# Attention product and its squares placed ahead of the weight transposes in a fused attention and mixture-of-experts kernel

## The chip, the core and the metric

The kernel runs on one core of a Trainium2 chip. The metric is device time in microseconds (us), the median of several executions. A profiled execution has a time of its own and a span, from its first to its last instruction; TensorE's granted clock is given as a share of full speed.

## The reference

The input x has 4 batches of 1024 tokens with 256 features, all in f32. First comes an attention over the features, not over the tokens:

```
xn = layernorm(x)
q, k, v = xn@Wq, xn@Wk, xn@Wv              # each (b, s, 256)
scores  = q^T k / sqrt(8)                  # (b, 256, 256), features by features
att     = (softmax(scores) v^T)^T @ Wo     # (b, s, 256)
x = x + layernorm(att)
```

Then a mixture of 16 experts, of which each token takes its best 4:

```
u = layernorm(x)
t = u * rsqrt(mean(u*u) + eps) * norm_w
logits = t @ gate_w.T + gate_b;  vals, idx = top_k(logits, 4);  gates = softmax(vals)
h = t @ w1[e].T + b1[e];  a = min(h[::2], 7);  b = clip(h[1::2], -7, 7)
y = (a * sigmoid(1.702 a) * (b + 1)) @ w2[e].T + b2[e]
x = x + layernorm(u + sum of gate * y over the 4 experts)
```

## The kernel before

The program has three phases. The **front** takes the batches one by one. The **steps** run each expert's two products over tiles of 256 routed rows. The **end** sums the results and normalizes. The change touches the front alone. The instruction streams of the engines are written out by hand, one block of code per engine, and each engine runs its own stream in order. Semaphores join them; no scheduler moves anything.

A batch is 8 tiles of 128 tokens (TB = 8), and the tile is the unit of nearly every operation. Instead of q, k and v, the front forms the Gram matrix of the normalized batch (`gram_of`, L840), turns the batch (L851), multiplies the Gram matrix from both sides (`scores_of`, L831), takes the softmax, and folds it with Wv and Wo into one 256 by 256 matrix, the mixer (`mixer_of`, L831). The attention output is then one product, `attend` (L874: 8 tiles, 32 matmuls in the trace), into PSUM banks 0 to 3. Of it the kernel needs each token's mean square, since Wo's columns are centred beforehand: ScalarE's `square` (L664) squares tile by tile with an accumulated sum and throws the squares themselves away into `square_out`. GpSimd raises variance plus eps to the power -1/2 (`power`, L490), VectorE adds the scaled output to X (`attention_added`, L1143), ScalarE takes the squares of the new X, GpSimd makes a second power, and VectorE writes the normalized u (`u_of`, L1159). TensorE turns u and multiplies it with the gate's weights (L887, L895), and VectorE chooses four experts and a row for every token.

`front(i)` works on batch i. Woven into it are three other streams:

- batch i+1's Gram matrix, scores, softmax and mixer;
- one quarter of the expert weights. They come through a ring of raw buffers by DMA (L362, L364), are turned by TensorE in 12 parts (`turn_weights`, L934, banks 6 and 7 in turn), and written to W as a high f16 part by ScalarE (`high_weights`, L650) and a low one by VectorE (`low_weights`, L1234). A part can be turned only when VectorE has done the part that had the same bank, and the turning of batch i+1 (L851) uses the same two banks, so it waits for parts 2 and 3;
- the rows of u of batches i-1 and i. ScalarE writes the high half of a tile into `stage` (`high_rows`, L596 to `stage`), VectorE the low half and the marks (`stage_rows`, L1220 to L1222), and GpSimd sends it to the experts' regions in HBM with four indirect DMAs (`scatter`, L507). `front(i)` sends tiles 2 to 7 of batch i-1 and then 0 and 1 of batch i.

GpSimd's order in a front, which has the two powers of batch i between scatters of batch i-1, is this:

```
if last_batch:
    scatter(i - 1, 1 - side, 2)
power(3 * i + 3)
if last_batch:
    scatter(i - 1, 1 - side, 3)
power(3 * i + 4)
if last_batch:
    for j in range(4, 7):
        scatter(i - 1, 1 - side, j)
if next_batch:
    power(3 * i + 5, 1)
```

A scatter waits for `staged` of its tile. After the last front GpSimd sends the remaining tiles 2 to 7 of batch 3, and the steps can load their first rows only when all rows have landed.

Of the kernel before, what the change touches and what calls it, by code (L numbers as in the profile page):

```python
# [6 lines left out]
ACT = mybir.ActivationFunctionType  # L7
# [21 lines left out]
def wait(engine, semaphore, value):  # L29

    if not isinstance(value, int) or value > 0:
        engine.wait_ge(semaphore, value)
# [21 lines left out]
def moe_block(nc, x, wq, wk, wv, wo, norm_w, gate_w, gate_b, w1, b1, w2, b2, out):  # L54
# [33 lines left out]
    with ExitStack() as ctx:  # L88
        def sb(name, shape, dt=F32):
            return ctx.enter_context(nc.sbuf_tensor(name, shape, dt))  # L90
# [57 lines left out]
        x_mean_neg = sb("x_mean_neg", [P, (B + 1) * TB])  # L148
        squares = sb("squares", [P, 2, TB])
        end_bias = sb("end_bias", [P, TB])  # L150
        square_out = sb("square_out", [P, 2, D], BF16)
        stage = sb("stage", [P, TB, ROW])
        raw1 = sb("raw1", [P, 2, C, O])
        raw2 = sb("raw2", [P, 2, C, D])
# [21 lines left out]
        passed = passed.bitcast(BF16)[:, 0:SPAN]  # L176
        xnT, gram, prod, mixer = (v.rearrange("p (c d) -> p c d", c=C) for v in (xnT, gram, prod, mixer))
        probs = gram
        uT = uT.rearrange("p (r n) -> p r n", r=2)

        def turn_of(side, j):
# [412 lines left out]
        def _(act):  # L594
# [47 lines left out]
            def high_weights(i, n):  # L642

                part_no, at = n % 3, i * (4 * WE) + n // 3 * WE
                act.wait_ge(w_turned, FILLS * i + n + 1)
                if part_no < C:
                    to, scale = W[:, bass.ds(at + part_no * O, O)], norm_scaled[:, part_no:part_no + 1]
                else:
                    to, scale = W[:, bass.ds(at + 2 * W1PART, W2PART)], W_SCALE
                act.activation(to, bank[6 + n % 2][:, :], ACT.Copy, scale=scale).then_inc(w_high, 1)  # L650

            def square(b, side, n):

                which, j = divmod(n, TB)
                if which == 0:
                    if j % 2 == 0:
                        act.wait_ge(att_done, TB // 2 * b + j // 2 + 1)
                    of, less = halves(j // 2)[j % 2], 0.0
                else:
                    act.wait_ge(x_added, TB * b + j + 1)  # L660
                    of, less = tile_x(b, j), x_mean_neg[:, bass.ds(b * TB + j, 1)]

                wait(act, squared, 2 * TB * b + n - 1)
                act.activation(square_out[:, n % 2, :], of, ACT.Square, bias=less,  # L664
                               accum_out=squares[:, which, j:j + 1]).then_inc(squared, 1)

            def front(i, side, next_batch=True, last_batch=True):
                def staging(j):
                    if last_batch:
                        high_rows(i - 1, 1 - side, j)  # L670

                high_weights(i, 0)
                high_weights(i, 1)
                staging(2)
                for j in range(TB):
                    square(i, side, j)
                staging(3)
                high_weights(i, 2)
                high_weights(i, 3)
                for j in range(TB):  # L680
                    square(i, side, TB + j)
                staging(4)
                if next_batch:
                    gram_out(i + 1)
                    for t in range(TB // 2):
                        turned_out(i + 1, t)
                    prod_out(2 * i + 3)
                staging(5)
                u_out(i, 0)
                u_out(i, 1)  # L690
                if next_batch:
                    exp_scores(i + 1)
                u_out(i, 2)
                u_out(i, 3)
                staging(6)
                high_weights(i, 4)
                high_weights(i, 5)
                staging(7)
                if next_batch:
                    prod_out(2 * i + 4)  # L700
                act.wait_ge(gate_in_ready, i + 1)
                act.activation(gate_e[:], gate_e[:], ACT.Exp).then_inc(gate_exp_done, 1)
                if next_batch:
                    mixer_out(i + 1)
                high_weights(i, 6)
                high_weights(i, 7)
                high_rows(i, side, 0)
                high_weights(i, 8)
                high_rows(i, side, 1)
                for n in range(9, FILLS):  # L710
                    high_weights(i, n)
# [49 lines left out]
                    high(s - FIRST, c - FIRST)  # L761


            act.activation(square_out[0:1, 0, 0:1], square_out[0:1, 1, 0:1], ACT.Sigmoid)
            for c in range(RING):
                step(0, c)
            with act.Fori(1, ROUNDS - 1) as m:
# [42 lines left out]
        def _(pe):  # L810
# [56 lines left out]
            def attend(b):  # L867

                pe.wait_ge(mixer_copied, b + 1)
                pe.wait_ge(xnT_copied, TB // 2 * (b + 1))  # L870
                wait(pe, counted, b)
                for j in range(TB):
                    for c in range(C):
                        last = pe.matmul(halves(j // 2)[j % 2], xnT[:, c, j * P:(j + 1) * P], mixer[:, c, :],  # L874
                                         start=(c == 0), stop=(c == C - 1))
                    if j % 2:
                        last.then_inc(att_done, 1)
# [40 lines left out]
            def turn_weights(i, n):  # L918

                part_no, r = n % 3, n // 3 % 2  # L920
                if part_no == 0:
                    pe.wait_ge(raw_loaded[r], i * 128 + n // 6 * 64 + 64)

                wait(pe, w_low, FILLS * i + n - 1)
                if n in (0, 4):
                    pe.wait_ge(xnT_copied, TB // 2 * (i + 1 if n == 0 or isinstance(i, int) and i == B - 1 else i + 2))
                to = bank[6 + n % 2]
                for c in range(2):
                    for q in range(C):
                        if part_no < C:  # L930
                            of = raw1[:, r, q, c * D + part_no * P:c * D + (part_no + 1) * P]
                        else:
                            of = raw2[:, r, q, c * P:(c + 1) * P]
                        last = pe.transpose(to[:, c * D + q * P:c * D + (q + 1) * P], of, ident[:, :])  # L934
                last.then_inc(w_turned, 1)

            def front(i, side, next_batch=True):
                turn_weights(i, 0)
                turn_weights(i, 1)
                attend(i)  # L940
                turn_weights(i, 2)
                turn_weights(i, 3)
                if next_batch:
                    gram_of(i + 1, side)
                    scores_of(i + 1)
                logits_of(i, side)
                turn_weights(i, 4)
                turn_weights(i, 5)
                if next_batch:
                    mixer_of(i + 1)  # L950
                ranks_of(i)
                for n in range(6, FILLS):
                    turn_weights(i, n)
# [113 lines left out]
        def _(dve):  # L1067
# [70 lines left out]
            def attention_added(b, n, meanwhile):  # L1138

                dve.wait_ge(squared, 2 * TB * b + TB)  # L1140
                power(squares[:, 0, :], 1.0 / D, n, meanwhile=meanwhile)
                for j in range(TB):
                    dve.scalar_tensor_tensor(out=tile_x(b, j), in0=halves(j // 2)[j % 2], scalar=rstd[:, j:j + 1],  # L1143
                                             in1=tile_x(b, j), op0=ALU.mult, op1=ALU.add).then_inc(x_added, 1)
# [92 lines left out]
            def front(i, side, next_batch=True, last_batch=True):  # L1237
                def fill(rows_of=None, weights_of=()):

                    if last_batch and rows_of is not None:  # L1240
                        stage_rows(i - 1, 1 - side, rows_of)
                    for n in weights_of:
                        low_weights(i, n)

                if next_batch:
                    norm_of(i + 1, side, 3 * i + 2)
                fill(2, (0, 1))
                attention_added(i, 3 * i + 3, lambda: fill(3, (2, 3)))
                u_of(i, side, 3 * i + 4, next_batch, lambda: fill(4))
                fill(5)  # L1250
                if next_batch:

                    softmax_of(i + 1, meanwhile=lambda: norm_stats(i + 2, 1 - side))
                fill(6)
                choose(i, lambda: fill(7, (4, 5)))
                gates_of(i)
                places_of(i, side)
                fill(None, (6,))
                stage_rows(i, side, 0)
                fill(None, (7, 8))  # L1260
                stage_rows(i, side, 1)
                fill(None, range(9, FILLS))
# [217 lines left out]
```

## Time and profile before

| | us |
|---|---|
| three executions: median (lowest, highest) | 667.31 (665.02, 674.26) |
| the profiled execution: its time | 667.96 |
| its span | 666.2 |
| first instruction to the landing of the last row | 277.5 |
| steps | about 332 to 597 |

Busy in the span: TensorE 529.1 us (79%), VectorE 480.2 (72%), GpSimd 449.2 (67%), ScalarE 313.4 (47%). Most of that is in the steps, where TensorE is at 9 tenths or more of each slice. In the front no engine is: the page's slices show TensorE between 2 and 9 tenths. The mean granted clock over the span is 0.885 of full speed. How to read the views further down: a timeline row has its start in us from the span's start, its duration, engine, line and tiles, and in brackets how long its engine had been idle before it and whose end it had waited for. A line that writes `area` writes one of several buffers in it (`turns`, `xnT`, `gram`, `probs`, `uT` and others).

### The profile page before, as it was taken

What the parts mean: (1) busy time and instruction counts of PE and PEld (TensorE: products, weight loads), DVE (VectorE), ACT (ScalarE), POOL (GpSimd) and SP (SyncE); (2) the same over time, 40 slices, a digit from 0 to 9 for tenths busy, and PEclk for the clock granted to TensorE, in tenths of its full rate; (3) what the DMA queues carried; (4) which work ended last, traced back from release to release, by engine and by line L of the source; (5) the groups of instructions that cost most, each with busy time, mean ns of one, the idle gap of its engine ahead of it and who ended that gap; (6) DMA issues with size and microseconds to landing.
All of it is one profiled execution on the core that took longest, in us unless ns stands there. A gap on an engine that the chain in (4) does not pass through costs nothing.

```text
span 666.2 us, 15525 instructions
## 1 busy us (share of the span) xinstructions
PE 529.1 (79%) x3923; PEld 454.7 (68%) x3924; DVE 480.2 (72%) x1286; ACT 313.4 (47%) x665; POOL 449.2 (67%) x364
## 2 busy tenths in 40 slices
PE   0889789689774540099999999999999999983973
PEld 0777667567663520088888888888888888872752
DVE  5236847947835660179989999999999999983675
ACT  1146346436345240035555555555555555554662
POOL 2001268768677677828878888888888878885773
PEclk9999779969766555589999999999999999996997
DMA  6991163453463357549998899998999899903783
GB/s 223 316 370 56 53 196 136 142 197 128 145 193 124 123 196 289 162 87 127 129 120 130 119 136 138 127 128 130 124 134 128 122 131 127 129 4 94 262 260 141
DMA packets 167524, 101.20 MB, mean 152 GB/s; under 512 B 118944, under 2 KB 153136, under 8 KB 167488
## 3 DMA queue, kind: packets, MB, share of 16 engines
q1 hardware_dynamic: 138592, 65.06, 41.1%
q0 software_dynamic: 28896, 35.70, 28.0%
q8 instruction: 17, 0.28, 0.2%
q14 instruction: 19, 0.16, 0.1%
HBM read 26.57 MB, written 57.18 MB: 126 GB/s over the span
## 4 chain that ended last, share of the span: by engine, by line
PE 55%; DVE 10%; SPq 9%; DMA 8%; issue 7%; POOL 7%; ACT 3%; DVEq 0%; ACTq 0%; POOLq 0%
PE bank L996 25%; PE bank L1009 13%; PE bank L874 5%; POOL expert_rows L507 5%; DMA W<-result_sums 4%; SPq L405 3%; PE bank L831 3%; PE bank L840 2%; PE bank L895 2%; DVE W L1234 2%; DMA raw<-in_L_ffn_w 2%; PE bank L934 2%; SPq L409 1%; SPq L401 1%; SPq L400 1%
## 5 line engine op out<-in xcount | busy, mean ns | idle before, releaser
L553 POOL DMA_INDIRECT result_sums<-area,marks x158 | 258.7, 1637 | 65.1 <-issue 29.2
L996 PE MATMUL bank<-area,W 128*128 128x256 f16 x1896 | 221.9, 274 | 37.2 <-DMA area<-expert_rows 37.2
L996 PEld LDWEIGHTS bank<-area,W 128*128 x1896 | 186.1, 98 | 60.9 <-issue 38.1
L507 POOL DMA_INDIRECT expert_rows<-stage,row_i x128 | 126.2, 986 | 59.1 <-issue 35.2
L1365 DVE TENSOR_SCALAR area<-bank,bias_ring 128x256 f32<-128x256 f32 x316 | 137.8, 477 | 18.5 <-PE bank L996 9.6
L1009 PE MATMUL bank<-W,area 128*128 x948 | 116.4, 273 | 1.3 <-ACT area L745 1.3
L1009 PEld LDWEIGHTS bank<-W,area 128*128 128x128 f16 x948 | 92.6, 98 | 12.6 <-issue 1.9
L745 ACT ACTIVATE area<-bank,marks 128x256 f32<-128x256 f32 x158 | 74.2, 473 | 43.3 <-PE bank L1009 41.3
L596 ACT ACTIVATE area<-area 128x512 f16<-128x512 f32 x79 | 49.8, 630 | 72.1 <-DVE area L1385 70.5
L735 ACT ACTIVATE area<-area 128x512 f32<-128x512 f32 x79 | 49.8, 630 | 61.9 <-DVE area L1365 61.2
L490 POOL TENSOR_TENSOR rstd_both<-var_eps,pow_half 128x8 f32<-128x8 f32 (+1 forms) x21 | 31.1, 1483 | 70.1 <-DVE var_eps L1105 60.3
L934 PE MATMUL bank<-ident,raw 128*128 128x128 f32 x192 | 40.2, 369 | 28.2 <-DVE W L1234 18.0
L1385 DVE SCALAR_TENSOR_TENSOR area<-area 128x512 f32<-128x512 f32 x79 | 54.7, 692 | 8.2
L1381 DVE SCALAR_TENSOR_TENSOR area<-area 128x512 f32<-128x512 f32 x79 | 54.7, 692 | 2.7
L934 PEld LDWEIGHTS bank<-ident,raw 128*128 128x128 f32 x192 | 30.9, 191 | 35.5 <-DVE W L1234 18.5
L1373 DVE TENSOR_TENSOR area<-area 128x512 f16<-128x512 f32 x79 | 53.9, 682 | 0.7 <-ACT area L596 0.7
L596 ACT ACTIVATE area<-bank 128x512 f32<-128x512 f32 x48 | 27.1, 597 | 51.7 <-PE bank L831 20.3
L650 ACT ACTIVATE W<-bank,norm_scaled 128x512 f16<-128x512 f32 x32 | 21.6, 688 | 31.6 <-PE bank L934 31.6
L576 POOL TENSOR_TENSOR W<-W 128x256 f32<-128x256 f32 x32 | 23.4, 756 | 15.4 <-DMA W<-result_sums 15.3
L874 PE MATMUL bank<-area 128*128 128x256 f32 x128 | 33.2, 425 | 0.0
L840 PE MATMUL bank<-area 128*128 128x256 f32 x128 | 30.4, 398 | 3.5 <-DVE area L1124 3.5
L874 PEld LDWEIGHTS bank<-area 128*128 128x128 f32 x128 | 27.7, 220 | 4.6
(157 smaller groups left out, 588.8 us busy)
## 6 DMA issues: line engine op xcount, KB each, us to landing
raw<-in_L_ffn_w SPq DMA_DIRECT2D x32, 256.0 KB, 3.4
result_sums<-zero_rows SPq DMA_DIRECT2D x2, 4096.0 KB, 21.2
W<-result_sums SPq DMA_DIRECT2D x32, 256.0 KB, 4.7
expert_rows<-zero_rows SPq DMA_DIRECT2D x17, 288.0 KB, 2.6
X<-in_L_attn_x SPq DMA_DIRECT2D x8, 512.0 KB, 5.2
raw<-in_L_ffn_w SPq DMA_DIRECT2D x32, 128.0 KB, 3.6
out<-W SPq DMA_DIRECT2D x8, 512.0 KB, 3.8
result_sums<-area,marks POOLq DMA_INDIRECT x158
```

The costliest lines, as they stand in the source:

```text
L507: pool.indirect_dma_start(rows, bass.IndirectOffsetOnAxis(ap=row_i[:, side, j * TOP + k:j * TOP + k + 1], axis=0), stage[:, j, :], None).t ...
L553: pool.indirect_dma_start(sums[c % 2], bass.IndirectOffsetOnAxis(ap=marks[:, c, h, 0:1].bitcast(U32), axis=0), y_t[:, c % RESULTS, h, :], ...
L596: return act.activation(to, of, ACT.Copy)
L745: act.activation(y_t[:, c % RESULTS, h, :], bank[4 + h][:, 0:D], ACT.Copy, scale=marks[:, c % RING, h, 1:2]).then_inc(y_ready, 1)
L874: last = pe.matmul(halves(j // 2)[j % 2], xnT[:, c, j * P:(j + 1) * P], mixer[:, c, :], start=(c == 0), stop=(c == C - 1))
L934: last = pe.transpose(to[:, c * D + q * P:c * D + (q + 1) * P], of, ident[:, :])
L996: last = pe.matmul(to, of, uT2[:, c % DATA, 2 * u_part + h, :], start=(n == 1), stop=(n == 3 * C))
L1009: last = pe.matmul(to, act_hl[:, c % 2, C * a_part + h, t * P:(t + 1) * P], W[:, bass.ds(at + (2 * W1PART + w_part * W2PART + h * D), D)], ...
L1365: last = dve.tensor_scalar(to[:, r, i * T:(i + 1) * T], h[:, i * T:(i + 1) * T], bias_ring[:, slot, C * k + i:C * k + i + 1], most * H_SCA ...
L1373: dve.tensor_tensor(act_hl[:, c % 2, C:2 * C].rearrange("p k t -> p (k t)"), b_t[:, c % 2, :], act_hl[:, c % 2, 0:C].rearrange("p k t -> p ...
L1381: dve.scalar_tensor_tensor(out=b_t[:, r, :], in0=b_t[:, r, :], scalar=(1.0 - LIMIT) * H_SCALE, in1=a_t[:, r, :], op0=ALU.max, op1=ALU.mult ...
L1385: dve.scalar_tensor_tensor(out=b_t[:, r, :], in0=b_t[:, r, :], scalar=A_SCALE / H_SCALE ** 2, in1=sig_t[:, r, :], op0=ALU.mult, op1=ALU.mu ...
```

## The change

TensorE's `front` runs `attend(i)` before `turn_weights(i, 0)` and `(i, 1)`, no longer behind them. ScalarE's `front` takes the 8 squares of the attention output first, then tile 2's high half, then the high parts of weights 0 and 1; the 8 squares of X come before tile 3's high half and weights 2 and 3, no longer behind them. VectorE asks for the first power and only then stages tile 2 and makes low parts 0 and 1 (before, these stood ahead of the wait for the squares). It asks for the second power and only then stages tile 3, makes low parts 2 and 3, and stages tile 4. GpSimd's code is not touched. The squares are written to 8 slots that lie over `uT`, in place of a buffer of 2 slots, and each waits for the square 8 before it in place of the one 2 before it.

```diff
--- before.py
+++ after.py
@@ -148,7 +148,6 @@
         x_mean_neg = sb("x_mean_neg", [P, (B + 1) * TB])
         squares = sb("squares", [P, 2, TB])
         end_bias = sb("end_bias", [P, TB])
-        square_out = sb("square_out", [P, 2, D], BF16)
         stage = sb("stage", [P, TB, ROW])
         raw1 = sb("raw1", [P, 2, C, O])
         raw2 = sb("raw2", [P, 2, C, D])
@@ -176,6 +175,7 @@
         passed = passed.bitcast(BF16)[:, 0:SPAN]
         xnT, gram, prod, mixer = (v.rearrange("p (c d) -> p c d", c=C) for v in (xnT, gram, prod, mixer))
         probs = gram
+        square_out = uT.bitcast(BF16).rearrange("p (j d) -> p j d", j=TB)
         uT = uT.rearrange("p (r n) -> p r n", r=2)
 
         def turn_of(side, j):
@@ -660,8 +660,8 @@
                     act.wait_ge(x_added, TB * b + j + 1)
                     of, less = tile_x(b, j), x_mean_neg[:, bass.ds(b * TB + j, 1)]
 
-                wait(act, squared, 2 * TB * b + n - 1)
-                act.activation(square_out[:, n % 2, :], of, ACT.Square, bias=less,
+                wait(act, squared, 2 * TB * b + n - TB + 1)
+                act.activation(square_out[:, j, :], of, ACT.Square, bias=less,
                                accum_out=squares[:, which, j:j + 1]).then_inc(squared, 1)
 
             def front(i, side, next_batch=True, last_batch=True):
@@ -669,16 +669,16 @@
                     if last_batch:
                         high_rows(i - 1, 1 - side, j)
 
+                for j in range(TB):
+                    square(i, side, j)
+                staging(2)
                 high_weights(i, 0)
                 high_weights(i, 1)
-                staging(2)
                 for j in range(TB):
-                    square(i, side, j)
+                    square(i, side, TB + j)
                 staging(3)
                 high_weights(i, 2)
                 high_weights(i, 3)
-                for j in range(TB):
-                    square(i, side, TB + j)
                 staging(4)
                 if next_batch:
                     gram_out(i + 1)
@@ -761,7 +761,7 @@
                     high(s - FIRST, c - FIRST)
 
 
-            act.activation(square_out[0:1, 0, 0:1], square_out[0:1, 1, 0:1], ACT.Sigmoid)
+            act.activation(square_out[0:1, TB - 1, 0:1], square_out[0:1, TB - 2, 0:1], ACT.Sigmoid)
             for c in range(RING):
                 step(0, c)
             with act.Fori(1, ROUNDS - 1) as m:
@@ -935,9 +935,9 @@
                 last.then_inc(w_turned, 1)
 
             def front(i, side, next_batch=True):
+                attend(i)
                 turn_weights(i, 0)
                 turn_weights(i, 1)
-                attend(i)
                 turn_weights(i, 2)
                 turn_weights(i, 3)
                 if next_batch:
@@ -1244,9 +1244,13 @@
 
                 if next_batch:
                     norm_of(i + 1, side, 3 * i + 2)
-                fill(2, (0, 1))
-                attention_added(i, 3 * i + 3, lambda: fill(3, (2, 3)))
-                u_of(i, side, 3 * i + 4, next_batch, lambda: fill(4))
+                attention_added(i, 3 * i + 3, lambda: fill(2, (0, 1)))
+
+                def fill_two():
+                    fill(3, (2, 3))
+                    fill(4)
+
+                u_of(i, side, 3 * i + 4, next_batch, fill_two)
                 fill(5)
                 if next_batch:
```

TensorE at the start of the program and of the first front. L831 `area,wvT` is the end of the mixer, L934 turns weights (8 matmuls are two parts), L874 is `attend`, L840 the Gram matrix of the next batch:

```order
 L831 MATMUL bank<-wos,area 128x256 x4
 L831 MATMUL bank<-area,wvT 128x256 x4
-L934 MATMUL bank<-ident,raw 128x128 x8
 L874 MATMUL bank<-area 128x256 x16
-L934 MATMUL bank<-ident,raw 128x128 x8
+L934 MATMUL bank<-ident,raw 128x128 x16
 L840 MATMUL bank<-area 128x256 x16
 L851 MATMUL bank<-ident,area 128x128 x16
```

All four parts of the weights now stand between `attend` and the Gram matrix; before, two of them stood ahead of `attend`.

VectorE in the front of batch 1, from `norm_of` (L1124) to the adding to X (L1143) and the second request for a power (L1150). L1105 asks for the first power, L1220 to L1222 stage a tile of rows, L1234 are low parts:

```order
 L1124 TENSOR_SCALAR area<-X,mv,rstd_both 128x256 x8
-L1220 TENSOR_TENSOR stage<-area,stage 128x256
-L1221 COPY stage<-token 128x16
-L1222 COPY stage<-dense 128x16
-L1234 SCALAR_TENSOR_TENSOR W<-bank,norm_scaled,W 128x512 x2
 L1105 TENSOR_SCALAR var_eps<-squares 128x8
 L1220 TENSOR_TENSOR stage<-area,stage 128x256
 L1221 COPY stage<-token 128x16
 L1222 COPY stage<-dense 128x16
-L1234 SCALAR_TENSOR_TENSOR W<-bank,W 128x512
-L1234 SCALAR_TENSOR_TENSOR W<-bank,norm_scaled,W 128x512
+L1234 SCALAR_TENSOR_TENSOR W<-bank,norm_scaled,W 128x512 x2
```

Tile 2's staging stood ahead of the request L1105 and now stands behind it; the staging that stood behind it (tile 3's) has gone behind the second request L1150. 

GpSimd in the same front, the same in both kernels. L507 x4 is the scatter of one tile, L490 is a power:

```order
22 L507 DMA expert_rows<-stage,row_i 73984x288 x4
23 L490 TENSOR_TENSOR rstd_both<-var_eps,pow_half 128x8
24 L507 DMA expert_rows<-stage,row_i 73984x288 x4
25 L490 TENSOR_TENSOR rstd_both<-var_eps,pow_half 128x8
26 L507 DMA expert_rows<-stage,row_i 73984x288 x12
27 L490 TENSOR_TENSOR rstd_both<-var_eps,pow_half 128x8
```

Nothing moved here: tile 2's scatter, first power, tile 3's scatter, second power, tiles 4 to 6, third power.

## Rows read from the trace of the kernel before

**Rows 1.** Chain of waits, 38 to 140 us: start, us, what.
```profile
41.31 6.99 PE bank L874 x32
49.17 6.92 PE bank L840 x32
...
84.06 3.66 DMA raw<-in_L_ffn_w
...
87.75 1.97 PE bank L934 x8
89.72 8.41 PE bank L874 x32
```

**Rows 2.** Chain of waits, whole span: batches 2 and 3, last rows.
```profile
140.03 8.85 PE bank L874 x32
...
192.57 8.19 PE bank L874 x32
...
275.01 2.45 DMA expert_rows<-stage,row_i
```

**Rows 3.** Timeline, TensorE's last weight part before batches 1, 2, 3.
```profile
83.72 1.12 PE L934 MATMUL bank<-ident,raw 128*128 128x128 f32 x4 [0.24 <-DVE W L1234]
...
134.22 1.12 PE L934 MATMUL bank<-ident,raw 128*128 128x128 f32 x4 [0.27 <-DVE W L1234]
...
186.24 1.11 PE L934 MATMUL bank<-ident,raw 128*128 128x128 f32 x4 [0.68 <-DVE W L1234]
```

**Rows 4.** Timeline, batch 1, around the first power.
```profile
92.30 0.96 POOL L507 DMA_INDIRECT expert_rows<-stage,row_i  x1 [0.81 <-DVE stage L1222]
...
99.03 0.17 DVE L1105 TENSOR_SCALAR var_eps<-squares 128x8 f32<-128x8 f32 x1 [6.35 <-ACT square_out L664]
...
99.29 1.67 POOL L490 TENSOR_TENSOR rstd_both<-var_eps,pow_half 128x8 f32<-128x8 f32 x1 [2.23 <-DVE var_eps L1105]
...
99.77 0.16 DVE L1222 COPY stage<-dense 128x16 f32<-128x16 f32 x1
...
101.11 3.21 DVE L1143 SCALAR_TENSOR_TENSOR X<-bank,rstd_both,X 128x256 f32<-128x256 f32 x8
```

**Rows 5.** Timeline, batch 1, around the second power.
```profile
105.69 0.28 DVE L1150 TENSOR_SCALAR var_eps<-squares 128x8 f32<-128x8 f32 x1 [1.37 <-ACT square_out L664]
...
106.05 1.90 POOL L490 TENSOR_TENSOR rstd_both<-var_eps,pow_half 128x8 f32<-128x8 f32 x1
...
106.42 0.16 DVE L1222 COPY stage<-dense 128x16 f32<-128x16 f32 x1
...
108.34 2.86 DVE L1159 TENSOR_SCALAR area<-X,x_mean,rstd_both 128x256 f32<-128x256 f32 x8 [1.75 <-PE bank L851]
...
112.68 0.69 DVE L1129 TENSOR_REDUCE row_max<-bank 128x2 f32<-128x512 f32 x1 [0.97 <-PE bank L831]
```

**Rows 6.** Timeline, batch 1, the third power and its request.
```profile
117.21 0.16 DVE L1105 TENSOR_SCALAR var_eps<-mv 128x8 f32<-128x8 f32 x1
...
124.23 1.85 POOL L490 TENSOR_TENSOR rstd_both<-var_eps,pow_half 128x8 f32<-128x8 f32 x1
```

**Rows 7.** Groups by line, 0 to 277 us: scatters, high and low parts.
```profile
L507 POOL DMA_INDIRECT expert_rows<-stage,row_i x128 | 126.2, 986 | 59.1 <-issue 35.2 <-DVE stage L1222 23.8
...
L1234 DVE SCALAR_TENSOR_TENSOR W<-bank,norm_scaled,W 128x512 f16<-128x512 f32 x32 | 23.5, 745 | 6.4 <-ACT W L650 5.7
...
L650 ACT ACTIVATE W<-bank,norm_scaled 128x512 f16<-128x512 f32 x32 | 21.6, 688 | 31.6 <-PE bank L934 31.6
```

**Rows 8.** Timeline, batch 3: adding to X, then u.
```profile
203.73 3.21 DVE L1143 SCALAR_TENSOR_TENSOR X<-bank,rstd_both,X 128x256 f32<-128x256 f32 x8
...
210.60 2.70 DVE L1159 TENSOR_SCALAR area<-X,x_mean,rstd_both 128x256 f32<-128x256 f32 x8 [1.40 <-POOL rstd_both L490]
```

**Rows 9.** Windows, TensorE: turning u and logits, batches 1, 3 (window, busy, clock).
```profile
112.30:118.30 6.00, 5.75 (x51) 1.00 0.31 121
211.40:221.70 10.30, 10.30 (x49) 0.50 0.30 114
```

## The prediction

> **What bounds the kernel now.** The chain of waits comes first. From 332 us on it is matmuls of the expert steps, which the change does not touch. Ahead of them it ends at 275.01 us with the last scatter of rows, landed at 277.5 [rows 2]. So what counts is when the front has fed GpSimd. The chain inside the front is read next: at the head of batch 1 it goes through the landing of raw weights (84.06 to 87.72), two turned weight parts (1.97 us) and `attend` (8.41) [rows 1]. TensorE had finished the last part of the batch before at 84.84 [rows 3], and everything `attend` itself needs was there, since nothing but the weight parts ahead of it waited for the DMA. `attend` starts 4.9 us later than it could (89.72 - 84.84), in batch 2 4.7 (140.03 - 135.34), in batch 3 5.2 (192.57 - 187.35) [rows 1 to 3]. This is the time the change can reach.
>
> The third view is GpSimd's timeline around the powers. The first power starts 0.3 us after its request (99.03, 99.29), because tile 2's scatter is over by then; VectorE adds to X at 101.11, 2.1 after the request [rows 4]. The second is asked at 105.69 and starts at 106.05, with no idle time ahead of it: tile 3's scatter has only just ended [rows 5]. The third is asked at 117.21 and starts at 124.23, behind tile 6's scatter [rows 6]. GpSimd's queue is in order and a power doesn't overtake a scatter, not even one that is itself waiting.
>
> **The change part by part.**
>
> *`attend` first.* Gain 4.9, 4.7 and 5.2 us in batches 1 to 3. After idle or thin stretches `attend` took 8.4, 8.9 and 8.2 us, against 6.99 in batch 0 [rows 1, 2]. TensorE enters it from the same thin weight parts as now (1.12 us for four matmuls, twice as long as at full clock), so I keep each batch's duration; a slower start costs up to some 1.4 more (8.41 - 6.99), which goes into the range. The weight parts lose nothing: their raw data land under `attend`. The Trainium skill, Perfetto Trace Analysis, section Optimization Strategies, asks to keep TensorE as highly utilized as possible. By that rule alone the sum would end here, 14.8 us below today, at 652.5; by the rows of GpSimd it goes on.
>
> *First power.* Now VectorE asks, then stages tile 2, and GpSimd must send tile 2 before it makes the power. The staging behind the request takes what tile 3's staging there takes today: 99.03 to 99.93, 0.9 us, ScalarE's high half included [rows 4]. The first scatter starts 0.81 after it [rows 4]. Four scatters at 0.99 with 0.3 of issue between (35.2 us over 117 such gaps in the page's waits; 126.2 over 128 for the work [rows 7]) occupy GpSimd for 4 x 0.99 + 3 x 0.3 = 4.85 us. The power behind a scatter takes 1.90 [rows 5], and VectorE starts 0.15 later. Request to adding: 0.9 + 0.81 + 4.85 + 1.9 + 0.15 = 8.6 us instead of 2.1, **+6.5** in batches 1, 2 and 3. GpSimd is free in time: in batch 1 its older scatters end 0.8 before 92.30. Batch 0 has no rows to send.
>
> *Second power.* The same with tile 3: staged 0.9 after the request (105.69 to 106.58 for tile 4 today), then 0.81, 4.85, 1.9 and 0.15: u starts 8.6 after the request. Today it is 108.34 - 105.69 = 2.65, set by the turning of batch i+1 [rows 5]. **+5.95** in batches 1 and 2. In batch 3, whose request comes 4.58 after 203.73 (as 105.69 after 101.11), it is 210.60 - 208.31 = 2.3 [rows 8, 4, 5], so **+6.3**.
>
> *Behind u.* Softmax follows u and one staged tile on VectorE. Today row_max starts 4.34 after u's start and has waited for the scores [rows 5]; with u so late the scores are there first, and it starts after 2.86 for u and between 0 and 0.9 for the staging, so 0.5 to 1.4 sooner relative to u: **-0.9** in batches 1 and 2. The gate's product follows u in the same way. In batch 3 nothing is regained.
>
> *Weight parts 0 to 3.* In batch 0 all four stand between `attend` and the Gram matrix. Part 2 needs the bank of part 0, whose high part now follows the squares: squares end 0.9 after `attend` ends, high 0.69, low 0.75 [rows 7], then part 2 0.5, low 1 done at 3.1, part 3 0.5: the Gram matrix starts 3.6 after `attend` instead of 0.87 (49.17 - 48.30) [rows 1]. `attend` starts 0 to 0.3 sooner. u and scores wait for this: **+2.5**. In batches 1 and 2 the Gram matrix (7 us) is hidden under the power's wait. Parts 2 and 3 get their low halves only behind the second request, about 1.8 us behind it, then come the turning of batch i+1 (16 matmuls, at most 3.9 us at 1.97 for 8 [rows 1]) and the scores, which today end 4.3 after the turning (108.34, 112.68) [rows 5]: 10.0 us in all, within the 8.6 + 3.4 after which VectorE reaches row_max.
>
> *Eight slots for the squares.* The wait for the square two before is met whenever a square is issued, since they finish in order. Nothing, between 0 and -0.3.
>
> *After batch 3* GpSimd's 24 last scatters and the steps follow at their present pace, so the shift is passed on whole. The chip time of the raw loads and row paddings moves along with it.
>
> **Sum.** Batch 0 +2.5; batch 1 -4.9 + 6.5 + 5.95 - 0.9 = +6.65; batch 2 -4.7 + 6.5 + 5.95 - 0.9 = +6.85; batch 3 -5.2 + 6.5 + 6.3 = +7.6. Together +23.6, and 667.96 for the profiled execution gives 691.6. That execution lay 0.65 above the median of the three shown, so I predict **691**, +3.6%. A measurement of this kernel tells about 2% from no change.
>
> **Rivals.**
>
> *The powers are not held.* Then the 14.8 us ahead of `attend` come back: 652.5 at best, and with batch 0's 2.5 and the Gram matrix later by 2.7 in two batches some 660. It decides if staging were ready before the request or if a power passed a waiting scatter; rows 6 and the unchanged GpSimd order speak against it. Chance 0.03.
>
> *The second hold is covered.* If something else sets u and softmax anyway, only first powers and batch 0 count: 2.5 + 1.6 + 1.8 + 1.3 = 7.2, 674.5. For it: u waits for TensorE today, not for the power [rows 5]. Against: 1.75 us of idle there cannot hide 6. Chance 0.06.
>
> *The clock drops too.* In batches 1 and 2 TensorE would idle some 5 us between the end of the Gram matrix (3.6 + 7 after `attend`) and part 2's low half (0.9 + 8.6 + 4.6 + 1.8 after it). After its long wait in batch 3 the granted clock was 0.50, that is 1.2 GHz, through the whole of the u turning and logits, 10.3 us against 6 at full clock [rows 9]. At that clock the scores take some 3.2 longer (their matmuls are some three quarters of the 4.3), which brings the 10.0 above to 13.2, 1.2 beyond the cover, and the logits take 4.3 longer: up to 5.5 per batch. With 2 in batch 0's Gram matrix and 1.4 for each `attend` that is 17 in all: half of it to the whole above the forecast, 699 to 708. The Trainium skill, TensorE: Matmul & The Clock Gate, section Loop structure matters more than you think, says that long waits between matmul bursts make TensorE run slow; rows 9 agree. Chance 0.14.
>
> Forecast: 0.77, with a range of its own from 685 (staging and release shorter, clock kinder) to 698. The range for 8 in 10 takes in the nearer part of the clock case: **684 to 700**. Slower by over 2% (above 680.7): 0.77 + 0.14 = 0.91. Within 2%: 0.06 and part of the first rival, 0.07. Faster by over 2%: 0.02.
>
> **What would show it.** In batch 1 of the changed profile `attend` begins with no wait for raw weights, within 0.3 us of the last part. The first power starts right behind four scatters, about 6.5 us after its request, the second likewise. GpSimd's idle time before L507 is put down to the staging L1222 more than today. The last scatter is issued near 298 us instead of 275. Wrong would be a power less than 3 us after its request in batches 1 to 3, or row_max waiting for the scores there, or a front that ends less than 15 us later.

## The result and the profile after

The changed kernel takes 688.58 us in the median of four executions (684.08 to 693.55), against 667.16 (665.02 to 674.26) for the kernel before. The ratio is 1.0323, with a 95% interval of 1.027 to 1.0375: the change makes the kernel 3.2% slower. The prediction was 691, with a range of 684 to 700. The profiled execution is the longest of the four: span 691.8 us, clock 0.870. Ratios and intervals, here and below, leave out executions more than 1.5% above the fastest of their kernel; the medians do not. Each group of experiments has executions of its own of the kernel before (medians of 663.5 to 666.9 us), so kernels of different groups are set side by side by their ratios.

The timeline of batch 1 in the kernel after shows the gain and the loss. Columns are as in [rows 3] to [rows 5]: start, duration, engine, line, tiles, and in brackets the idle time ahead and whose end it waited for.

```profile
92.45 1.11 PE L934 MATMUL bank<-ident,raw 128*128 128x128 f32 x4 [0.71 <-DVE W L1234]
93.36 8.35 PE L874 MATMUL bank<-area 128*128 128x256 f32 x32
...
102.62 0.17 DVE L1105 TENSOR_SCALAR var_eps<-squares 128x8 f32<-128x8 f32 x1 [5.12 <-ACT area L664]
...
103.34 0.17 DVE L1222 COPY stage<-dense 128x16 f32<-128x16 f32 x1
...
104.32 0.96 POOL L507 DMA_INDIRECT expert_rows<-stage,row_i  x1 [4.10 <-DVE stage L1222]
...
109.09 1.69 POOL L490 TENSOR_TENSOR rstd_both<-var_eps,pow_half 128x8 f32<-128x8 f32 x1
...
110.82 3.23 DVE L1143 SCALAR_TENSOR_TENSOR X<-bank,rstd_both,X 128x256 f32<-128x256 f32 x8 [5.91 <-POOL rstd_both L490]
```

The first two rows are the gain: `attend` (L874) follows the last weight part at once, where it came 4.9 us after it before [rows 1, 3]. The rest is the loss. The request for the first power is at 102.62 and tile 2 is staged at 103.51. GpSimd, idle for 4.10 us, then sends the tile's four scatters, and only at 109.09 makes the power. VectorE adds to X at 110.82, 8.20 us after the request; before it was 2.08 [rows 4]. The bracket of L1143 says where the time went: 5.91 us of idle time that ended with GpSimd's power.

The second power repeats it:

```profile
115.41 0.17 DVE L1150 TENSOR_SCALAR var_eps<-squares 128x8 f32<-128x8 f32 x1 [1.36 <-ACT area L664]
...
122.00 1.67 POOL L490 TENSOR_TENSOR rstd_both<-var_eps,pow_half 128x8 f32<-128x8 f32 x1
...
123.70 2.70 DVE L1159 TENSOR_SCALAR area<-X,x_mean,rstd_both 128x256 f32<-128x256 f32 x8 [5.54 <-POOL rstd_both L490]
...
126.82 0.68 DVE L1129 TENSOR_REDUCE row_max<-bank 128x2 f32<-128x512 f32 x1
```

From request to u it is 8.29 us instead of 2.65 [rows 5], and row_max starts 3.12 after u with no wait for the scores, where it took 4.34. GpSimd's waits add it up: before, its 128 scatters had 59.1 us of idle time ahead of them, 23.8 of it put down to the staging [rows 7]; after, it is this (groups by line, 0 to 300 us).

```profile
L507 POOL DMA_INDIRECT expert_rows<-stage,row_i x128 | 126.0, 984 | 84.2 <-DVE stage L1222 51.2 <-issue 33.0
```

The scatters cost the same (984 ns each, 986 before). GpSimd waits 27.4 us longer for its rows. The last scatter starts at 299.80 us, against 275.01 [rows 2]. The steps behind it are as long as before: their 1896 matmuls of L996 take 274 ns each in both pages and start from 282.4 to 592.7 us before, 307.2 to 616.6 after. (The "about 332" in the table of the kernel before is where the chain of waits reaches TensorE, not where the steps begin.)

### The profile page after: what moved, and what is told of

The parts are those of the page before. It is cut to its first block, busy times and chain, and to the rows that moved or that the text cites. A ratio compares the mean times of both kernels' runs of the same rounds, so it can differ in the third digit from the quotient of the medians.

```text
span 691.8 us, 15522 instructions
## 1 busy us (share of the span) xinstructions
PE 539.8 (78%) x3923; PEld 460.4 (67%) x3924; DVE 481.2 (70%) x1286; ACT 312.7 (45%) x665; POOL 449.4 (65%) x364
## 4 chain that ended last, share of the span: by engine, by line
PE 55%; DVE 10%; POOL 10%; issue 7%; DMA 7%; SPq 6%; ACT 4%; DVEq 0%; ACTq 0%; POOLq 0%
PE bank L996 26%; PE bank L1009 13%; POOL expert_rows L507 7%; PE bank L874 5%; DMA W<-result_sums 4%; PE bank L831 3%; PE bank L840 2%; PE bank L895 2%; PE bank L934 2%; POOL rstd_both L490 2%; SPq L405 2%; DVE W L1234 2%; ACT area L664 2%; POOL W L576 1%; DMA area<-expert_rows 1%
## 5 line engine op out<-in xcount | busy, mean ns | idle before, releaser
L553 POOL DMA_INDIRECT result_sums<-area,marks x158 | 259.4, 1642 | 65.4 <-ACT area L745 31.6
L996 PE MATMUL bank<-area,W 128*128 128x256 f16 x1896 | 221.4, 274 | 37.0 <-DMA area<-expert_rows 37.0
L996 PEld LDWEIGHTS bank<-area,W 128*128 x1896 | 186.1, 98 | 60.1 <-issue 37.5
L507 POOL DMA_INDIRECT expert_rows<-stage,row_i x128 | 126.0, 984 | 84.2 <-DVE stage L1222 51.2
L490 POOL TENSOR_TENSOR rstd_both<-var_eps,pow_half 128x8 f32<-128x8 f32 (+1 forms) x21 | 30.4, 1449 | 70.0 <-DVE var_eps L1105 61.0
L934 PE MATMUL bank<-ident,raw 128*128 128x128 f32 x192 | 39.1, 357 | 24.2 <-DVE W L1234 23.1
L934 PEld LDWEIGHTS bank<-ident,raw 128*128 128x128 f32 x192 | 29.4, 185 | 31.8 <-DVE W L1234 25.8
L840 PE MATMUL bank<-area 128*128 128x256 f32 x128 | 32.4, 418 | 3.5 <-DVE area L1124 3.5
L874 PE MATMUL bank<-area 128*128 128x256 f32 x128 | 34.0, 431 | 0.7 <-ACT area L596 0.7
L874 PEld LDWEIGHTS bank<-area 128*128 128x128 f32 x128 | 28.2, 224 | 6.1 <-ACT area L596 1.4
L840 PEld LDWEIGHTS bank<-area 128*128 128x128 f32 x128 | 26.9, 213 | 7.9 <-issue 3.6
```

Of the source, the lines that this page charges most:

```text
L507: pool.indirect_dma_start(rows, bass.IndirectOffsetOnAxis(ap=row_i[:, side, j * TOP + k:j * TOP + k + 1], axis=0), stage[:, j, :], None).t ...
L553: pool.indirect_dma_start(sums[c % 2], bass.IndirectOffsetOnAxis(ap=marks[:, c, h, 0:1].bitcast(U32), axis=0), y_t[:, c % RESULTS, h, :], ...
L840: last = pe.matmul(halves(4)[h], turn_of(side, j)[:, h * P:(h + 1) * P], turn_of(side, j), start=(j == 0), stop=(j == TB - 1))
L996: last = pe.matmul(to, of, uT2[:, c % DATA, 2 * u_part + h, :], start=(n == 1), stop=(n == 3 * C))
```

## The experiments

Theory A: each power is held on GpSimd behind the scatter of a tile whose staging the change puts behind the request for that power. Theory B, the rival: the reordering leaves TensorE idle in new places and its clock low, and this costs the time.

**Powers ahead of the scatters in the changed kernel.** The edit on GpSimd:

```diff
-                if last_batch:
-                    scatter(i - 1, 1 - side, 2)
                 power(3 * i + 3)
                 if last_batch:
-                    scatter(i - 1, 1 - side, 3)
+                    scatter(i - 1, 1 - side, 2)
                 power(3 * i + 4)
                 if last_batch:
-                    for j in range(4, 7):
+                    for j in range(3, 7):
                         scatter(i - 1, 1 - side, j)
```

> The changed kernel with one edit on GpSimd: the first power stands ahead of tile 2's scatter, the second ahead of tile 3's. Theory A (a power is held behind a scatter whose staging now follows the request): request to adding falls from 8.2 to about 2.1 us in batches 1 to 3, and the second power no longer sets u in batches 1 and 2; there the turning of the next batch does, some 3 us later after the attention product than in the kernel before, since the low halves of weights 2 and 3 come late. Sum against before: +2.5 in batch 0, -4.9 + 3.1, -4.7 + 3.1, -5.2: about 661 us. Theory B (TensorE's longer idle stretches and lower clock in the reordered front cost the time, the GpSimd order is incidental): the idle stretches stay, and the time stays near the changed kernel's, 680 to 689.

Measured: 659.38 us, ratio to before 0.9872 (0.9829 to 0.9915; the medians of the executions that enter it give 0.990). Theory A forecast 661. No code of TensorE, ScalarE or VectorE was touched, and 3.2% slower has become some 1% faster. Theory B, which had 680 to 689 here, is out. VectorE's rows in batch 1 (its L1103 and L1141 are the first request and the adding, L1148 and L1157 the second request and u):

```profile
104.27 0.17 DVE L1103 TENSOR_SCALAR var_eps<-squares 128x8 f32<-128x8 f32 x1 [5.15 <-ACT area L662]
...
106.48 3.22 DVE L1141 SCALAR_TENSOR_TENSOR X<-bank,rstd_both,X 128x256 f32<-128x256 f32 x8
111.06 0.17 DVE L1148 TENSOR_SCALAR var_eps<-squares 128x8 f32<-128x8 f32 x1 [1.37 <-ACT area L662]
...
116.68 2.67 DVE L1157 TENSOR_SCALAR area<-X,x_mean,rstd_both 128x256 f32<-128x256 f32 x8 [2.97 <-PE bank L849]
```

The request is answered after 2.21 us instead of 8.20, and u waits for the turning of the next batch (L849), no longer for the power: 5.62 us after its request, where it was 8.29.

**Staging back ahead of the requests in the changed kernel.** The other way to undo the hold, on ScalarE and VectorE:

```diff
+                staging(2)
                 for j in range(TB):
                     square(i, side, j)
-                staging(2)
+                staging(3)
...
                     square(i, side, TB + j)
-                staging(3)
...
-                attention_added(i, 3 * i + 3, lambda: fill(2, (0, 1)))
+                fill(2)
+                attention_added(i, 3 * i + 3, lambda: fill(3, (0, 1)))
...
-                    fill(3, (2, 3))
+                    fill(None, (2, 3))
```

> The changed kernel with tile 2 staged ahead of the first request and tile 3 directly behind it, on ScalarE and VectorE, as in the kernel before; GpSimd's order, the attention product's place and the deferred weight parts stay as changed. Theory A: tile 2's scatter runs under the attention product again. In batch 1 it can start only when the older scatters are over, so a hold of about 2 us is left: 662 to 668 us. Theory B: 680 to 689, since TensorE's order is that of the change.

Measured: 662.08 us, ratio 0.9952 (0.9918 to 0.9986), within theory A's forecast. This is the change without its hold, in GpSimd's old order: `attend` first, weight parts deferred. It is worth 0.5% here. Part of the reason is in its timeline of GpSimd in batch 1:

```profile
97.75 0.96 POOL L507 DMA_INDIRECT expert_rows<-stage,row_i  x1 [0.30 <-issue]
98.73 1.69 POOL L490 TENSOR_TENSOR rstd_both<-var_eps,pow_half 128x8 f32<-128x8 f32 x1
```

The power was asked at 95.62 and starts at 98.73, behind scatters that had followed each other without a wait for rows. Tile 2 was staged in time, but GpSimd was still busy with the tiles before, and X is added to 4.8 us after the request (in batch 2, 3.9). With `attend` earlier, GpSimd's backlog of rows holds the first power.

**The hold alone, in the kernel before.**

```diff
                 high_weights(i, 0)
                 high_weights(i, 1)
-                staging(2)
                 for j in range(TB):
                     square(i, side, j)
-                staging(3)
+                staging(2)
                 high_weights(i, 2)
                 high_weights(i, 3)
                 for j in range(TB):
                     square(i, side, TB + j)
+                staging(3)
                 staging(4)
...
-                fill(2, (0, 1))
-                attention_added(i, 3 * i + 3, lambda: fill(3, (2, 3)))
+                fill(None, (0, 1))
+                attention_added(i, 3 * i + 3, lambda: fill(2, (2, 3)))
...
```

Tile 3 likewise goes from the first power's fill to the second's on VectorE.

> The kernel before with the staging of tiles 2 and 3 put behind the first and second request, as the change has it, and nothing else of the change: weight parts, attention product and GpSimd keep their old places. Theory A: +6.1 for the first power in batches 1 to 3, +5.65 for the second less 1.2 regained at the softmax in batches 1 and 2, +6.0 in batch 3: +33, about 700 us, and more than the whole change, which has the attention product's gain of 14.8 against it. Theory B: nearer to the kernel before than to the changed one, under 678.

Measured: 699.06 us, ratio 1.0486 (1.0427 to 1.0544); forecast about 700. The hold costs 32 to 34 us by itself, more than the whole change. Its rows in batch 1, GpSimd:

```profile
103.07 0.95 POOL L507 DMA_INDIRECT expert_rows<-stage,row_i  x1 [8.59 <-DVE stage L1222]
...
107.84 1.69 POOL L490 TENSOR_TENSOR rstd_both<-var_eps,pow_half 128x8 f32<-128x8 f32 x1
...
115.88 1.04 POOL L507 DMA_INDIRECT expert_rows<-stage,row_i  x1 [6.35 <-DVE stage L1222]
...
120.74 1.67 POOL L490 TENSOR_TENSOR rstd_both<-var_eps,pow_half 128x8 f32<-128x8 f32 x1
```

Here `attend` sits in its old place, and GpSimd idles 8.59 us before tile 2 instead of 0.81. The four kernels, all with GpSimd's old order, make a table, each as a ratio to the kernel before of its own comparison:

| | no hold | hold |
|---|---|---|
| `attend` in its old place | 1 | 1.0486 |
| `attend` first, weight parts deferred | 0.9952 | 1.0323 |

Under the hold, `attend` first is worth 1.6% (10.9 us); without it 0.5%. The deferred weight parts are in both kernels of the lower row, so they don't tell the two apart; GpSimd's backlog, seen above, does.

**Eight slots alone, in the kernel before.** The squares over `uT` in eight slots, with the wait for the square eight before.

> The kernel before with the squares in eight slots over uT and the wait for the square eight before, nothing else. Both theories: no difference, within 0.3 us of before; each square still starts 0.49 us after the last.

Measured: 663.05 us against 665.12, ratio 0.9971 (0.9945 to 0.9997). From the adding to the second request, which is the eight squares, batch 1 takes 4.58 us (102.03 to 106.61), as it did before (101.11 to 105.69) [rows 4, 5]. The interval just excludes 1, but these rows show no difference, so what the 0.3% is stays open; it is a tenth of the change's effect and of the other sign.

**One hold of the two.** The changed kernel with the first power alone ahead of tile 2's scatter, and tiles 2 and 3 between the two powers.

> The changed kernel with only the first power moved ahead of tile 2's scatter on GpSimd; the second stays behind tile 3's scatter. Theory A: the first hold goes (8.2 to 2.1 us, in three batches: -18.3), the second stays at 8.3 from request to u: about 670 us. If the two holds overlapped, so that one alone decided, the time would be either at the changed kernel's 688 or at 659, the time with both powers moved.

Measured: 667.22 us, ratio 1.0046 (1.0012 to 1.008). On the 667.2 of the changed kernel's comparison that is 670.2, as forecast. VectorE's rows in batch 1 of this kernel (its L1104 and L1142 are the first request and the adding, L1149 and L1158 the second request and u):

```profile
95.87 0.17 DVE L1104 TENSOR_SCALAR var_eps<-squares 128x8 f32<-128x8 f32 x1 [4.54 <-ACT area L663]
...
98.08 3.21 DVE L1142 SCALAR_TENSOR_TENSOR X<-bank,rstd_both,X 128x256 f32<-128x256 f32 x8
...
102.66 0.17 DVE L1149 TENSOR_SCALAR var_eps<-squares 128x8 f32<-128x8 f32 x1 [1.37 <-ACT area L663]
...
110.86 2.70 DVE L1158 TENSOR_SCALAR area<-X,x_mean,rstd_both 128x256 f32<-128x256 f32 x8 [5.54 <-POOL rstd_both L490]
```

2.21 us for the power that was freed, 8.20 for the one that was not. The holds add; neither hides the other.

**Powers first in the kernel before.** The same GpSimd edit as in the first experiment, without the change.

> The kernel before with both powers ahead of the scatters on GpSimd, nothing of the change. Theory A: nothing is held there that is not covered, so 0 to -0.5 us (batch 3's second power could start 0.3 sooner). A rival, that GpSimd's order alone is worth the 6 us by which the changed kernel with powers first beats the kernel before: 659 us.

Measured: 666.40 us against 663.51, ratio 1.0044 (1.0008 to 1.008). Not 659, so the order alone gains nothing there. But the forecast of 0 to -0.5 us missed too: the kernel is 0.4% slower. The trace shows what the new order does to GpSimd in batch 1:

```profile
100.09 1.67 POOL L490 TENSOR_TENSOR rstd_both<-var_eps,pow_half 128x8 f32<-128x8 f32 x1 [7.91 <-DVE var_eps L1103]
101.96 1.04 POOL L507 DMA_INDIRECT expert_rows<-stage,row_i  x1 [0.20 <-issue]
```

Tile 2's rows were ready during `attend`, and GpSimd stood idle for 7.91 us ahead of a power that had not been asked for. The scatter that ran under `attend` before [rows 4] moved behind it. It is the same fault with the roles exchanged. In this profile the last scatter comes at 276.64 against 275.01, and 0.7 us of that were there at the first request of batch 0 (49.91 against 49.21), where the order can't have acted. So the rows show 0.9 us; the rest of the 2.9 between the medians I can't place.

With the first experiment this gives the worth of `attend` first a third time, now with powers first in both kernels: from 1.0044 to 0.9872, 1.7%, as much as under the hold. That kernel has the deferred weight parts too. The 14.8 us that the prediction saw ahead of `attend` are 2.2%, so most of them come through once GpSimd does not stand in between.

**Gram matrix freed from the weight parts.** The changed kernel with powers first; the next batch is turned in banks 2 and 3, and weight parts 2 and 3 move between the two score products.

```diff
-                        wait(pe, w_low, FILLS * (b - 1) + 3 + t)
+                        wait(pe, x_added, TB * b)
...
-                            last = pe.transpose(bank[6 + t % 2][:, (2 * c + j) * P:(2 * c + j + 1) * P],
+                            last = pe.transpose(bank[2 + t % 2][:, (2 * c + j) * P:(2 * c + j + 1) * P],
...
                 square(5, gram, wks).then_inc(prod_done, 1)
+                between()
```

ScalarE and VectorE take the halves of parts 2 and 3 there as well, and the turning of u waits until the turned batch is copied.

> The changed kernel with powers first, and with the Gram matrix freed from the weight parts: the next batch is turned in banks 2 and 3 (free once X is added) in place of 6 and 7, weight parts 2 and 3 are turned between the two score products, and their high and low halves follow there. If what is left against the ideal is the wait of the Gram matrix and the turning for parts 0 to 3, u comes about 10.7 us after the attention product in place of 13.3: some 2 us less in each of batches 0, 1 and 2, 653 to 655 us. If VectorE or the logits set that stretch, no gain: 659 to 661.

Measured: 653.32 us, ratio 0.9845 (0.9782 to 0.9908), the fastest kernel of the study. The time in us is the forecast one, but the kernel before took 1.6 us less in this comparison than in that of powers first. Against that kernel's 0.9872 the gain is 0.3%, with an uncertainty of 0.8%: neither the forecast 6 us nor none is excluded by the times. The rows are plainer. From the first request to row_max it takes 13.64, 15.05 and 15.17 us in batches 0 to 2, against 16.44, 16.75 and 18.44 with powers first alone. In batch 1 u comes 10.6 us after `attend` ends, where it was 13.3. Its chain of waits in batch 1 no longer reads like the old one:

```profile
103.71 0.89 PE bank L849 x8
...
110.90 0.96 POOL expert_rows L507
112.17 0.96 POOL expert_rows L507
```

Behind the scores it runs on GpSimd's scatters, one after the other. Between the first requests of batches 1 and 2 (45.85 us, 50.75 before), GpSimd's groups are these:

```profile
L507 POOL DMA_INDIRECT expert_rows<-stage,row_i x32 | 31.6, 989 | 9.4 <-issue 9.1 <-DVE stage L1228 0.3
L490 POOL TENSOR_TENSOR rstd_both<-var_eps,pow_half 128x8 f32<-128x8 f32 x3 | 5.0, 1671 | 3.3 <-DVE var_eps L1111 3.1
```

31.6 of scatters, 9.1 of issue between them and 5.0 of powers make 45.7 of the 45.85 us; the 3.1 us of waiting for the request lie ahead of the window's first power. A better order of the other engines has next to nothing to win in that stretch; fewer or cheaper scatters, which I did not try, might.

**The changed kernel again.**

> The changed kernel unaltered, once more. Its first profile had the two mixer products and the attention product of batch 0 at half clock (3.80, 3.80 and 9.12 us), work that stands ahead of every change in batches 1 to 3, and a softmax of batch 1 that starts 7.8 us late after batch 0. If that belongs to the order (nothing fills TensorE's wait for the mixer any more), it comes again: 7 to 8 us late. If it is the chance of one execution, this profile has 2.0, 2.0 and about 7 us there and the softmax of batch 1 about 2.2 to 2.5 us late; the time stays 1.032 of before within 0.005 either way.

Measured: 686.86 us, ratio 1.03 (1.0253 to 1.0347). The half clock in batch 0 differs from one execution to the next of the same kernel. The windows of TensorE (stretch, length, busy, granted clock, DMA share, GB/s), first in the first profile of the change, then in this one:

```profile
36.00:38.00 2.00, 2.00 (x7) 0.50 1.06 363
...
40.00:42.00 2.00, 2.00 (x5) 0.50 1.07 369
```

```profile
36.00:38.00 2.00, 1.61 (x8) 1.00 1.06 350
...
40.00:42.00 2.00, 1.31 (x7) 1.00 1.06 361
```

In this execution row_max of the next batch starts at 65.50, 2.65 us later than before, instead of 7.8. Batch 1's first request is 3.0 us earlier than before at 96.02, and X is added to at 104.23, again 8.21 after the request. The last scatter starts at 293.34, 18.3 later than before.

But it was not one execution alone. The profile of powers first has it as well, in the two mixer products and `attend` of batch 0 (chain of waits):

```profile
36.88 3.80 PE bank L829 x8
...
41.35 3.79 PE bank L829 x8
...
45.82 9.16 PE bank L872 x32
```

Of the six profiles with the new order in batch 0, two have all three at half clock and one (653.32 us) the first product only; of the five with the old order, two (the hold alone, eight slots alone) have the first product only. It falls behind the same wait of 3.0 us in both orders, and TensorE's work up to the end of the mixer is the same in both. That speaks against the change as its cause; whether the new order makes it last longer, eleven profiles can't tell.

**Batch 0 alone in the old order, in the changed kernel.**

> The changed kernel with batch 0 alone in the old order (weight parts 0 and 1 ahead of the attention product, high and low halves of parts 0 to 3 in their old places). By the prediction's term for batch 0 it is 2.5 us faster than the changed kernel (0.36%). If the order also causes the half clock in batch 0's mixer, 5 us more.

Measured: 683.12 us (677.35 to 690.62), ratio 1.02 (1.0148 to 1.0252; 681.81 is the median of the four executions that enter it), against 1.03 for the changed kernel on the same chip. The difference of 1% has an uncertainty of about 0.7%, so 0.36% fits and the sum of both terms (1.1%) fits as well. The profile is plainer: it has no half clock in batch 0, as the one it is compared with, and row_max starts at 63.59, 1.9 us sooner than there.

## Why the prediction was right, and which of its terms missed

The first profile carries 5 us of half clock in batch 0, which came and went between executions of one kernel, so the second one (span 684.9) is the measure for the sizes.

| step | forecast | second profile of the change |
|---|---|---|
| request to adding, batches 1 to 3 | 8.6 us | 8.2 in each |
| second request to u | 8.6 | 8.3 in each |
| u to row_max | 3.4 | 3.11 |
| Gram matrix after `attend`, batch 0 | 3.6 | 3.65 |
| batch 0's term (row_max of batch 0) | +2.5 | +2.65 |
| batch 1's term | +6.65 | +4.9 |
| batch 2's term | +6.85 | +6.0 |
| last stretch (batch 3) | +7.6 | +4.8 |
| sum | +23.6 | +18.3 |

The time that was forecast, 691, was met within 2.4 us by the first comparison, and part of that is luck. The last scatter of its profile came 24.8 us late, close to the sum, but with the 5 us of half clock in it; the terms themselves were 5.3 us too high together. By the second comparison, 3.0%, the change costs 20 us.

*GpSimd in order, power behind the waiting scatter.* Right, and shown from both sides: the hold alone costs 32 us, and either way of taking it away turns 3.2% slower into faster. With the powers not held the kernel runs at 659, which is what the first rival's own sum gave ("some 660"); its condition, that the change leaves the powers free, did not hold.

*Its price.* Over by 0.3 to 0.4 per power. I took 1.90 us for a power behind a scatter from one row [rows 5]; in these places it takes 1.67 to 1.69. Six powers, some 2 us of the 5 too many.

*`attend` first.* Right that it starts within 0.3 us of the last part. The gain was undersized in two batches of three. From row_max of one batch to the first request of the next the time falls by 5.7 (36.2 to 30.5), 4.5 (37.1 to 32.6) and 6.7 us (38.2 to 31.6), where I had 4.9, 4.7 and 5.2. I had read only the gap ahead of `attend` and kept its duration. In batch 1 that is the step that missed: `attend` itself ran 0.8 us faster (7.83 against 8.60 in the timelines). In batch 3 it gives 0.5 (7.92 against 8.38), and the other 1.0 us stays open; in batch 2 it ran as before (9.05, 9.04).

*Softmax regained.* 1.2 us (4.34 less 3.11) instead of 0.9, and the scores did not hold it, as argued.

*Batch 3.* The weakest term. Of its 7.6 only 4.8 came: 0.7 less by the two cheaper powers, 1.5 less by the larger gain ahead of the request, and 0.7 less behind u, where I had passed the shift on whole (u is 19.0 us later than before, 229.63 against 210.60 [rows 8], the last scatter 18.3).

*The clock.* My rival priced it at 8 to 17 us, with TensorE idle between Gram matrix and turning and at half clock behind it. In the first profile of the change the turning in batch 1 did slow down, 3.40 us for 16 matmuls, and the scores behind it ran at full clock:

```profile
116.95 3.40 PE L851 MATMUL bank<-ident,area 128*128 128x128 f32 x16 [4.36 <-DVE W L1234]
120.19 1.89 PE L831 MATMUL bank<-wks,area 128*128 128x256 f32 x8
```

The idle time of 4.36 is the gap that I had put at some 5, and the granted clock was 0.50 from 117 to 119 us, within the turning. It stayed under the power's hold: row_max of this batch has no wait for the scores. So the rival's place was right, and its price was near zero there. The same half clock in batch 0, where no power's hold covers it, cost 5 us in one profile and nothing in another of the same kernel.

*The slots.* Forecast were 0 to -0.3 us. The comparison gives -0.3% (about 2 us, 0.2 to 3.7), the rows nothing.

*The rule on TensorE's utilization.* The Trainium skill, Perfetto Trace Analysis, section Optimization Strategies, sets the goal of keeping TensorE's utilization as high as possible. By that alone the prediction's sum would have ended at 652.5, 2.2% below the kernel before. The change follows it for TensorE's wait for weights and loses 21 us; with GpSimd's order and the Gram matrix's banks changed too, the kernel is 1.6% faster. Most of what the rule promised was there, but behind GpSimd's queue.

## What to carry to other kernels

When work is moved behind a request on one engine, look up what the engine that serves the request has queued ahead of it, and whether any of that now waits for the moved work. Here the code of GpSimd was not touched and every line moved was short; the cost was the queue in between, four scatters that had run under another product and now ran with everyone waiting. Placing the short, urgent operation ahead of the bulk in the server's queue repaired it here. In the kernel before it gained nothing (0.4% slower), and GpSimd idled there for 7.91 us ahead of a request that had not come: the order of a queue has to follow the order in which its inputs become ready, and must be looked at again with each change of that order.

## What the runs showed that I had not expected

The granted clock in batch 0's mixer differed between two executions of the same kernel: 0.50, that is 1.2 GHz, from 36 to 48 us in one, 1.00 in the other, behind the same wait of 3.0 us. Five of the eleven profiles show it, three in the first mixer product alone and two through `attend`. Mixer and `attend` then took 3.80, 3.80 and 9.12 us instead of 2.01, 2.01 and 7.19. A term of 2 or 3 us in such a place can't be read from one profile.

GpSimd in the front is closer to its limit than its busy share shows. A batch costs it 32 scatters of 0.99 us, each with 0.30 of issue, and three powers of 1.67: 46 us. The kernel before had 50.75 us for a batch, and 36.7 of it counted as busy. The 0.30 us between two scatters is counted as idle, but in none of the eleven profiles did one scatter follow another in less, however long its rows had been staged.
